# An audio tower on one core: batches' matmul operands padded to 128 partitions, pair counts on VectorE, last second tokens in other banks, a new list of stages

**Profile.** How to read it: one execution, slowest core, us unless ns; L and a number is a source line. 1 busy time by engine, 2 the same in 40 slices (tenths; PEclk the granted TensorE clock), 3 DMA queues, 4 the chain that set the end, 5 groups by cost and what they waited for, 6 DMA issues and landing times.

```text
span 394.1 us, 11137 instructions
## 1 busy us (share of the span) xinstructions
PE 335.6 (85%) x3550; PEld 279.6 (71%) x3550; DVE 273.1 (69%) x846; ACT 210.3 (53%) x599; POOL 180.9 (46%) x205
## 2 busy tenths in 40 slices
PE   6579999996998997323899999999999999999980
PEld 2348687774886775211499999999988888888970
DVE  6864569988987876476378787887665656565650
ACT  2462767765869743300598788798433333333420
POOL 8820003107477786475777775000067275620230
PEclk9955566867769855555999999999999999999996
DMA  6413007062111111014244445222244444433300
GB/s 192 138 39 109 2 22 193 2 169 54 39 37 48 47 44 44 22 44 137 84 137 145 158 141 156 88 82 109 90 162 160 155 163 164 162 136 135 124 23 12
DMA packets 26563, 39.10 MB, mean 99 GB/s; under 512 B 7046, under 2 KB 12022, under 8 KB 26508
## 3 DMA queue, kind: packets, MB, share of 16 engines
q1 hardware_dynamic: 19660, 28.57, 21.8%
q0 software_dynamic: 6848, 9.81, 9.4%
HBM read 11.57 MB, written 6.41 MB: 46 GB/s over the span
## 4 chain that ended last, share of the span: by engine, by line
PE 66%; DVE 18%; ACT 6%; issue 5%; DVEq 1%; DMA 1%; POOLq 0%; SPq 0%; ACTq 0%
PE ps_qk L1511 4%; PE ps_tok L1511 4%; PE ps_qk L1512 3%; PE ps_tok L1512 3%; PE ps_sim L1531 3%; PE ps_sim L1530 3%; PE ps_qk L1513 3%; PE ps_sim L1532 3%; PE ps_tok L1513 3%; DVE wg_sb L1191 3%; PE ps_norm L1531 3%; PE ps_tok L1406 3%; PE ps_qk L1378 3%; PE ps_norm L1530 3%; PE ps_norm L1532 3%
## 5 line engine op out<-in xcount | busy, mean ns | idle before, releaser
L625 POOL DMA_INDIRECT out<-row x47 | 46.2, 984 | 96.2 <-DVE row L1221 55.4
L591 POOL DMA_INDIRECT rows<-row,pos x48 | 60.0, 1250 | 25.8 <-issue 15.7
L843 ACT ACTIVATE wqkv_sb<-ps_tok 128x512 f16<-128x512 f32 x60 | 35.6, 597 | 43.6 <-PE ps_tok L1513 43.5
L843 ACT ACTIVATE wqkv_sb<-ps_qk 128x512 f16<-128x512 f32 x61 | 36.2, 597 | 35.1 <-PE ps_qk L1513 34.4
L602 POOL DMA_INDIRECT row<-rows,gidx x47 | 44.8, 952 | 17.2 <-issue 13.6
L1191 DVE SCALAR_TENSOR_TENSOR wg_sb<-ps_tok,wqkv_sb 128x512 f16<-128x512 f32 x60 | 39.3, 688 | 16.5 <-ACT wqkv_sb L843 10.3
L1191 DVE SCALAR_TENSOR_TENSOR wg_sb<-ps_qk,wqkv_sb 128x512 f16<-128x512 f32 x61 | 40.0, 687 | 13.6 <-ACT wqkv_sb L843 6.7
L1530 PE MATMUL ps_norm<-w2h,wqkv_sb 128*128 x244 | 44.5, 219 | 0.7 <-DVE wg_sb L1191 0.7
L1532 PE MATMUL ps_norm<-w2h,wg_sb 128*128 x244 | 44.4, 219 | 0.0
L1531 PE MATMUL ps_norm<-w2l,wqkv_sb 128*128 x244 | 44.4, 219 | 0.0
L1531 PE MATMUL ps_sim<-w2l,wqkv_sb 128*128 x240 | 43.7, 219 | 0.0
(11 more groups left out here) (291 smaller groups left out, 918.9 us busy)
## 6 DMA issues: line engine op xcount, KB each, us to landing
wraw<-w1s SPq DMA_DIRECT2D x75, 256.0 KB
wraw<-in_L_ffn_W SPq DMA_DIRECT2D x8, 256.0 KB, 3.9
wraw<-in_L_ffn_W SPq DMA_DIRECT2D x4, 512.0 KB, 7.6
w1row<-in_L_ffn_W SPq DMA_DIRECT2D x4, 512.0 KB, 9.6
wqkv_sb<-in_L_attn_w_qkv SPq DMA_DIRECT2D x1, 768.0 KB, 5.3
rows<-row,pos POOLq DMA_INDIRECT x48, 3.4
row<-rows,gidx POOLq DMA_INDIRECT x47
out<-row POOLq DMA_INDIRECT x47
```

The lines of the kernel that those rows point to most:

```text
L591: pool.indirect_dma_start(rows, bass.IndirectOffsetOnAxis(ap=pos[:, b, j:j + 1], axis=0), row[0:TOK, NT * b + j, :], None).then_inc(sent, 16)
L625: pool.indirect_dma_start(out_rows, bass.IndirectOffsetOnAxis(ap=row[0:n, t, DEST:DEST + 1].bitcast(U32), axis=0), row[0:n, t, 0:D], None, ...
L843: act.activation(hhi[:, u % 3, at], HPS[u % 2][:, at], ACT.Relu).then_inc(h_high, 1)
```

**Starting point.**

- time, median of 3 runs: 396.02 us (393.74 to 401.97)
- the profiled execution: 395.8 us
- its span in the profile: 394.1 us
- TensorE (PE) busy: 335.6 us (85%)
- VectorE (DVE) busy: 273.1 us (69%)
- ScalarE (ACT) busy: 210.3 us (53%)
- GpSimd (POOL) busy: 180.9 us (46%)

**Reference program.**

```python
# x: (8, 32, 750)
x_diff = concat([0, xt[:, 1:] - xt[:, :-1]], axis=1)          # xt: (8, 750, 32)
x_emb = einsum('btc,dc->btd', x_diff, W_ve) + b_ve            # D = 128
x_smooth = (ewma(x_emb) + flip(ewma(flip(x_emb)))) * 0.5      # alpha 0.1
h = einsum('btd,ed->bte', x_smooth, W_lin) + b_lin
# attention over the channels: 8 heads of 64
xn = l2norm(layernorm(h)) * sqrt(128) * gamma
q, k, v = split(xn @ w_qkv)                                   # (b, h, 64, n)
attn = softmax(einsum('bhdn,bhen->bhde', l2norm(q) * exp(temperature), l2norm(k)) * 8)
h = h + merge(einsum('bhde,bhen->bhdn', attn, v)) @ w_out
# experts: the best 2 of 8 for each of the 6000 tokens, F = 512
xf = layernorm(h)
probs = softmax(xf @ Wr + br); vals, idx = top_k(probs, 2)
h = h + sum_e cw[:, e] * (relu(xf @ W1[e] + b1[e]) @ W2[e] + b2[e])
```

**Change tried.** The operands of the batches' matmuls get 128 partitions instead of 33 or 97. The rows past the used ones are zeroed once, on GpSimd and VectorE, and the matmuls contract over all of them. The running count of tokens per pair leaves TensorE (`RUNNING`, `counts`): VectorE sums the mask over a batch's six tiles per partition and adds it up in `msum` (bf16), and one matmul with ones brings the sum over partitions into `RANK`. The second tokens of the last batch go to the two banks of `ps_qk`. `WARM` goes from 24 to 20, the warm-up matmuls stand ahead of the wait for the tables and write `ps_norm`. `ORDER` is another list of the same stages; waits on `consts` are renumbered.

```diff
-WARM = 24
+WARM = 20
-CONSTS = 18
+CONSTS = 32
...
-        ik = sb("ik", [KA, 2 * KA])
-        qk_w = sb("qk_w", [KA, 2 * HD])
+        ik = sb("ik", [128, 2 * KA])
+        qk_w = sb("qk_w", [128, 2 * HD])
...
-        SR = sb("SR", [KS, B, T])
-        R = sb("R", [KS, 2, NC2])
+        SR = sb("SR", [128, B, T])
+        R = sb("R", [128, 2, NC2])
...
-        g_sb = sb("g_sb", [KS, 2, 2, KA], BF16)
+        g_sb = sb("g_sb", [128, 2, 2, KA], BF16)
...
-        qk_parts = sb("qk_parts", [KS, 3, 2 * HD], BF16)
-        k_sb = sb("k_sb", [KA, 2, HD])
-        prod = sb("prod", [KA, 2, 2 * HD])
+        qk_parts = sb("qk_parts", [128, 3, 2 * HD], BF16)
+        k_sb = sb("k_sb", [128, 2, HD])
+        prod = sb("prod", [128, 2, 2 * HD])
...
-        counts = sb("counts", [1, B, NP])
+        msum = sb("msum", [TOK, B + 1, NP], BF16)
+        mrow = sb("mrow", [TOK, NP])
...
-        TOK2 = ps_tok2[0:TOK, :, 0:3 * NC2].rearrange("p a (j n) -> p a j n", n=NC2)
+        tok2 = [(ps_qk if b == B - 1 else ps_tok2)[0:TOK, :, 0:3 * NC2].rearrange("p a (j n) -> p a j n", n=NC2)
+                for b in range(B)]
...
             const(pool.memset(SR[32:64, 0, :], 1.0))
+            const(pool.memset(SR[64:128, 0, :], 0.0))
...
-            const(pool.memset(g_sb[32:64, :, :, :], 0.0))
-            const(pool.memset(qk_parts[32:64, :, :], 0.0))
-            const(pool.memset(R[32:64, :, :], 0.0))
-            const(pool.memset(SR[32:64, 1:3, :], 1.0))
-            const(pool.memset(attn[:, :, :, :], 0.0))
-            const(pool.memset(SR[32:64, 3:5, :], 1.0))
-            const(pool.memset(SR[32:64, 5:8, :], 1.0))
+            const(pool.memset(g_sb[:, :, :, :], 0.0))
+            const(pool.memset(qk_parts[:, :, :], 0.0))
+            const(pool.memset(R[:, :, :], 0.0))
+            const(pool.memset(prod[:, :, :], 0.0))
+            for b in range(1, B):
+                const(pool.memset(SR[32:64, b, :], 1.0))
+                const(pool.memset(SR[64:128, b, :], 0.0))
+                if b == 2:
+                    const(pool.memset(attn[:, :, :, :], 0.0))
             const(pool.memset(onesb[:, :], 1.0))
+            const(pool.memset(msum[:, 0, :], 0.0))
...
             for g in range(2):
                 step(dve, dve.memset(diff[:, g, 0:1], 0.0))
+            for area in (ik[:, :], qk_w[:, :], k_sb[:, :, :]):
+                step(dve, dve.memset(area, 0.0))
...
                 step(dve, dve.tensor_reduce(sums[:, 0, :], exl[:, b % 2], AX, ALU.add))
+                dve.wait_ge(done["top2"], b + 1)
+                dve.tensor_reduce(mrow[:, :], mask[:, b % 2].rearrange("p j e -> p e j"), AX, ALU.add)
...
+                dve.tensor_tensor(msum[:, b + 1, :], mrow[:, :], msum[:, b, :], ALU.add).then_inc(counted, 1)
...
                 dve.wait_ge(done["rank"], b + 1)
-                dve.tensor_copy(counts[:, b, :], RUNNING).then_inc(counted, 1)
...
-                    last = pe.matmul(TOKS[:, j, :], lhsT=SR[0:KA, b, TOK * j:TOK * j + TOK], rhs=ik[:, :],
+                    last = pe.matmul(TOKS[:, j, :], lhsT=SR[:, b, TOK * j:TOK * j + TOK], rhs=ik[:, :],
...
-                    pe.matmul(NQ[:, p:p + 1], lhsT=prod[:, b % 2, 128 * p:128 * p + 128], rhs=ones[0:KA, 0:1],
+                    pe.matmul(NQ[:, p:p + 1], lhsT=prod[:, b % 2, 128 * p:128 * p + 128], rhs=ones[:, 0:1],
...
-                    last = pe.matmul(NK[64 * i:64 * i + 64, :], lhsT=ones[0:KA, 0:64], rhs=kp[:, i], start=True, stop=True)
+                    last = pe.matmul(NK[64 * i:64 * i + 64, :], lhsT=ones[:, 0:64], rhs=kp[:, i], start=True, stop=True)
...
-                if b >= 1:
+                if b == B - 1:
+                    pe.wait_ge(done["copy_u"], B)
+                    pe.wait_ge(done["prods"], 2 * B)
+                elif b >= 1:
                     pe.wait_ge(done["norm2"], b)
                     pe.wait_ge(done["square"], b)
                     pe.wait_ge(done["copy_c"], b)
...
-                for j in range(NT):
-                    pe.matmul(RUNNING, lhsT=onesb[0:TOK, 0:1], rhs=mask[:, b % 2, j, :], start=(j == 0),
-                              stop=(b == 0 and j == NT - 1))
-                if b:
-                    pe.matmul(RUNNING, lhsT=ones[0:1, 0:1], rhs=counts[:, b - 1, :], start=False, stop=True)
                 pe.matmul(RANK, lhsT=tri[0:TOK, 0:TOK], rhs=mask[:, b % 2], start=True, stop=False)
-                if b:
-                    pe.matmul(RANK, lhsT=ones[0:1, 0:TOK],
-                              rhs=counts[:, b - 1:b, :].to_broadcast((1, NT, NP)), start=False, stop=False)
...
-                          start=False, stop=True).then_inc(done["rank"], 1)
+                          start=False, stop=False)
+                pe.matmul(RANK, lhsT=onesb[0:TOK, 0:TOK],
+                          rhs=msum[:, b:b + 1, :].to_broadcast((TOK, NT, NP)), start=False,
+                          stop=True).then_inc(done["rank"], 1)
...
-            pe.matmul(COUNT, lhsT=ones[0:1, :], rhs=counts[:, B - 1, :], start=True, stop=True).then_inc(counts_ps, 1)
+            pe.matmul(COUNT, lhsT=onesb[0:TOK, :], rhs=msum[:, B, :], start=True, stop=True).then_inc(counts_ps, 1)
...
+            for _ in range(WARM):
+                pe.matmul(ps_norm[:, :], lhsT=ident16[:, :], rhs=w2h[:, 0:512], start=True, stop=True)
+            turn_x(0)
             pe.wait_ge(table_ready, 3)
-            for _ in range(WARM):
-                pe.matmul(HPS[1][:, 0:512], lhsT=ident16[:, :], rhs=w2h[:, 0:512], start=True, stop=True)
-            turn_x(0)
             hidden(0)
```

More of the change, by code:

```diff
@@ L92 @@
 ORDER = """
[L93 to L117, removed]
@@ L118 @@
-var2.7 copy_c.7 rho2.7 norm2.7 top2.7 exp_logits.7 rank.7 scatter.6 shares.7 place.7 scatter.7
+smooth_a.0 tokens.0 copy_s.0 var.0 rho.0 qk_high.0 kappa.0 qk_split.0 gram.0 copy_gram.0 gram_rest.0
+gram_mid.0 gram_low.0 turn.0 shift_w.0 tokens.1 smooth_b.0 qk.0 high_w.0 copy_s.1 copy_turn.0 copy_k.0 var.1
+sim.0 rho.1 low_w.0 kappa.1 rest.0 gram.1 copy_gram.1 prods.0 gram_rest.1 norms.0 clamp.0 gram_mid.1 roots.0
+tokens.2 gram_low.1 qk.1 copy_s.2 high_w.1 scores.0 copy_k.1 var.2 rho.2 turn.1 prods.1 kappa.2 sim.1 exps.0
@@ new lines @@
+norms.1 copy_turn.1 gram.2 copy_gram.2 probs.0 gram_rest.2 clamp.1 union.0 gram_mid.2 roots.1 copy_u.0 low_w.1
+tokens.3 gram_low.2 copy_s.3 turn.2 var.3 copy_turn.2 px.0 copy_px.0 qk.2 tokens2.0 scores.1 rho.3 copy_k.2
+kappa.3 prods.2 exps.1 gram.3 copy_gram.3 square.0 sim.2 gram_rest.3 probs.1 tokens.4 gram_mid.3 copy_s.4
+copy_c.0 norms.2 shift_w.1 union.1 var2.0 gram_low.3 var.4 clamp.2 rho2.0 rho.4 norm2.0 top2.0 turn.3 copy_u.1
+roots.2 qk.3 px.1 copy_turn.3 exp_logits.0 copy_k.3 kappa.4 gram.4 copy_px.1 scores.2 copy_gram.4 gram_rest.4
@@ new lines @@
+shift_w.2 prods.3 high_w.2 tokens2.1 low_w.2 exps.2 tokens.5 norms.3 copy_s.5 probs.2 gram_mid.4 rank.0
+union.2 var.5 clamp.3 square.1 gram_low.4 place.0 rho.5 shares.0 var2.1 sim.3 roots.3 copy_u.2 qk.4 copy_c.1
+scores.3 rho2.1 px.2 copy_k.4 norm2.1 shift_w.3 shift_w.4 kappa.5 gram.5 prods.4 copy_px.2 tokens2.2
+copy_gram.5 gram_rest.5 tokens.6 top2.1 exps.3 rank.1 scatter.0 probs.3 square.2 norms.4 var2.2 exp_logits.1
+union.3 copy_s.6 gram_mid.5 copy_c.2 var.6 place.1 rho2.2 norm2.2 rho.6 high_w.3 shares.1 gram_low.5 turn.4
@@ new lines @@
+clamp.4 copy_u.3 sim.4 roots.4 qk.5 top2.2 kappa.6 copy_k.5 px.3 scores.4 prods.5 copy_turn.4 turn.5 low_w.3
+copy_px.3 copy_turn.5 rank.2 tokens2.3 gram.6 exps.4 copy_gram.6 scatter.1 probs.4 gram_rest.6 square.3
+place.2 norms.5 tokens.7 var2.3 gram_mid.6 exp_logits.2 shares.2 union.4 copy_c.3 rho2.3 clamp.5 copy_s.7
+var.7 norm2.3 sim.5 copy_u.4 gram_low.6 roots.5 turn.6 px.4 qk.6 copy_px.4 copy_turn.6 top2.3 scores.5
+exp_logits.3 copy_k.6 prods.6 rho.7 rank.3 exps.5 kappa.7 probs.5 tokens2.4 place.3 gram.7 square.4 norms.6
@@ new lines @@
+copy_gram.7 var2.4 copy_c.4 union.5 rho2.4 shares.3 gram_rest.7 gram_mid.7 norm2.4 copy_u.5 sim.6 px.5 clamp.6
+gram_low.7 roots.6 copy_px.5 top2.4 qk.7 high_w.4 rank.4 exp_logits.4 tokens2.5 copy_k.7 scores.6 scatter.2
+exps.6 prods.7 square.5 norms.7 shares.4 probs.6 union.6 sim.7 copy_c.5 var2.5 place.4 clamp.7 rho2.5 norm2.5
+copy_u.6 top2.5 roots.7 scores.7 px.6 copy_px.6 exp_logits.5 rank.5 shares.5 place.5 exps.7 probs.7 tokens2.6
+square.6 copy_c.6 var2.6 union.7 rho2.6 low_w.4 scatter.3 scatter.4 norm2.6 turn.7 top2.6 copy_u.7 px.7
@@ L119 @@
+exp_logits.6 shares.6 copy_turn.7 copy_px.7 rank.6 tokens2.7 scatter.5 place.6 square.7 copy_c.7 var2.7 rho2.7
+scatter.6 norm2.7 top2.7 exp_logits.7 rank.7 shares.7 place.7 scatter.7
 """
@@ L309, in audio_tower @@
         COUNT = ps_small[:, 384:384 + NP]
-        RUNNING = ps_small[0:1, 416:416 + NP]
         BEFORE = ps_tok2[0:NB, 1, 256:257]
@@ L388, in audio_tower @@
         qk_rest_ready = sem("qk_rest_ready")
-        qk_rest = prod[:, 0, :]
+        qk_rest = prod[0:KA, 0, :]
         def chained(semaphore):
@@ L642, in _ @@
```

(49 more changed lines are left out.)

**Forecast.** It took TensorE as the bound from 24 to 54 us and VectorE, near 88 us, from 54 to 150. Savings of 10, 8, 4 and 2.5 us less about 2 gave about 23 us: 373 us, range 361 to 387 (8 in 10).

**Outcome.** New time over old: 0.9692, so faster.

The changed kernel takes 383.59 us (median of 4 runs, 381.92 to 385.78) against 396.44 us for the kernel before, in rounds on the same chip: a ratio of 0.9692, 95% interval 0.964 to 0.9744. It is faster by 12.9 us. (Ratios leave out executions that fell into a slower state, while medians are of all executions, so a ratio can differ from the quotient of two medians.)

The account below looks back on a forecast made before the run.

Parts of the forecast that it names:

- Being busy is not enough for the clock; zero rows count: Batches' matmuls: the clock rises only after full-height matmuls; operands padded with zeros should count as a full array.
- 10 us saved up to 54 us: 24 to 54 us: 29.3 us of TensorE work shrink to about 18; waits keep some back, 10 us saved.
- In 54 to 150 us VectorE becomes the bound, 8 us saved: 54 to 150 us: TensorE falls to near 70 us, VectorE becomes the bound near 88, 8 us saved.
- About 4 us in the last ranks and second tokens: 150 to 171 us: about 4 us less, from tokens 3.05 to 1.64 us and a 0.85 us count pair gone per batch.
- the sum: The prediction's adding of savings by stretch, before 193 us: 10, 8, 4 and 2.5 us, against about 2 us of costs.
- The warm-up: 2.5 us: Warm-up before the expert stage, 7.09 us for 24 matmuls: starts earlier and has 20, saving 2.5 us.
- the 23 us: Whole kernel: the forecast gain, about 23 us, because TensorE's clock rises through the batches.
- 18 us booked up to 150 us: Two forecast savings: 10 us in 24 to 54 us and 8 us in 54 to 150 us.

**Why the prediction was right, and where its steps missed.**

**The main cause.** The kernel got 12.9 us faster (396.44 to 383.59 us, ratio 0.9692, 0.964 to 0.9744), mainly because the batches' matmuls, padded with zero rows to 128 partitions, run at the high clock for much longer. With the matmuls alone put back to 33 and 97 rows, and fills, list, counts and warm-up kept, the kernel took 393.33 us (ratio 0.9937, 0.9876 to 0.9998): about 9.7 us of the gain gone. The granted clock between 54 and 150 us was 0.84 in the changed kernel, 0.71 with the rows put back, and 0.73 before; the mean clock of a whole execution was 0.863 or more in all 25 recorded with padding and 0.847 or less in all 31 recorded without. The parts do not add up to the gain: with the counts alone back on TensorE the kernel lost 5.6 us, so what one part brings depends on the others.

**"Being busy is not enough for the clock; zero rows count": right, though padding does not fix when the clock rises.** Before, TensorE was busy for 29.3 of 30 us from 24 to 54 us, at 1.2 GHz. The prediction read that the clock rises once matmuls of full height have come; but there such matmuls already stood from 30.2 to 34.5 us, and the clock stayed at 0.50 until 54 us. In padded kernels it left 0.50 between 27 and 30 us in four traces and between 42 and 45 us in two. In the changed kernel the twelve matmuls of a batch's tokens, at 34.5 us, took 1.52 us; with the counts alone moved back they took 2.79 us at 38.2 us, as much as with 33 rows, although they had 128. What settles this moment stays open. The gain up to there holds even so: the second tokens of batch 0 started at 52.0 to 55.3 us in the six padded traces and at 57.7 and 58.3 us in the two without padding. The gain is not in the matmul itself: at the high clock one matmul of the second tokens took 280 ns with 97 rows before and 281 ns (medians) with 128 after. The Trainium skill, "TensorE: Matmul & The Clock Gate", section "Why this matters for your kernels", says that a single matmul over 32 rows takes the time of one over 128; these rows agree for 97 against 128. The same page, section "What's actually happening", has the clock set by how busy the engine has lately been; by the busy time of these traces that is not enough: TensorE was busy for 29.32 of 30 us at 0.50 before, for 87.13 of 96 us at 0.71 with the rows put back and for 75.47 of 96 us at 0.84 with padding. The measurement decides.

**"10 us saved up to 54 us": half of it came.** The second tokens of batch 0 start 5.6 us earlier (57.7 to 52.1 us). The prediction took nearly the whole stretch at the high clock. The changed kernel is at 0.50 until 27 us and falls back between 42 and 48 us, after a stretch (39 to 42 us) in which VectorE was busy for 2.79 of 3 us and TensorE for 1.08.

**"In 54 to 150 us VectorE becomes the bound, 8 us saved": wrong in kind, and too much.** The prediction had VectorE's total as the limit, 88 us of the 96. From the second tokens of batch 0 to those of batch 7 the time fell from 99.0 to 94.8 us, by 4.2. TensorE's busy time did fall, by 13.8 us to 75.5 (near 70 was forecast), and VectorE is busy for 85.8 of 96 us; but VectorE's total is not what binds. With the counts back on TensorE VectorE was busy for 3.4 us less in that stretch, and the kernel took 389.24 us, 5.6 us more. What binds is a chain that alternates between the engines. Where it stalls on VectorE, TensorE runs dry, its clock falls, and the work behind it is slow: 2.61 us of work in the 9 us up to 84 us, then 12.0 us in 12 us at 0.50. Those stalls are VectorE operations held by GpSimd's weight subtractions: with these cut to one column the clock from 84 to 96 us was 1.00 and the kernel took 378.41 us, 5.2 us less. How much of that is the stalls themselves and how much the clock was not tried apart. The kernel before had such stalls too: beside a subtraction at 93.06 us a VectorE operation took 2.30 us, TensorE was busy for 0.53 of 3 us, and the clock was 0.50 until 102 us. The Trainium skill, "SBUF — State Buffer", section "SBUF: two separate sides", says that VectorE operations with two SBUF inputs and a GpSimd operation take turns at one pair of ports, one blocking the other for its whole length. The two held operations (1.96 and 2.31 us, each with two inputs in SBUF) fit that: each ends within 0.02 us of the subtraction beside it. One in the kernel before, a conversion of 125 x 12 numbers with a single input, took 2.17 us beside the subtraction at 67.85 us and ended within 0.03 us of it too, so two inputs are not what all the held operations share.

**"About 4 us in the last ranks and second tokens": 2.7 us.** The last `place` is 12.5 us earlier after the second tokens of batch 7 were 9.8 us earlier. The sum booked 0.85 us for the count matmul pair of each batch; in all eight batches the counts' matmuls were 8.5 us of TensorE work on TensorE and 2.5 us with the sums on VectorE, 0.75 us less per batch. The other banks for the last second tokens can bring nothing in this list: `rank.6` stands ahead of them, and it needs `norm2.6` itself, the wait that the new banks avoid. That is read from the list, not tried.

**The scatters were missing from the sum.** GpSimd issues 48 of them, one every 1.49 us. Before, six of them came after the last positions were written and the last started 10.3 us behind; after the change nine came, and the last started 14.6 us behind. So of 12.5 us only 9.1 reached the first gather. With six more scatters the kernel took 391.75 us, 8.2 us more, though the batches ended at the same time. Time won at the very end of the batches would now be lost in that queue; time won earlier is not, as the queue then starts earlier: without the subtractions the last positions were written 3.7 us earlier and the first gather came 6.5 us earlier.

**"The warm-up: 2.5 us": 2.0 won, 1.1 given back.** From first gather to first expert matmul went from 8.4 to 6.4 us. But the warm-up ends at 177.4 us and the rows come 3.4 us later; TensorE's clock was at 0.50 when the expert stage began, from 181.85 to 184 us, and that stage took 202.25 us where it had taken 201.15 (end of the span less start of its first matmul). With the subtractions cut to one column the clock was 1.00 at its start, and the stage took 201.1 us.

So the direction, the main mechanism and the time within its range held; the 23 us were nearly double the measured 13. The failed step, 18 us booked up to 150 us, is that the high clock was taken to hold through the batches, with VectorE's total as the next limit and the end of the batches as the only gate of the expert stage; measured were 5.6 and 4.2 us, a clock of 0.50 from 84 to 96 us behind a stall, and 3.4 us lost to the scatters. The new list by itself is not shown to matter: with the old one the changed kernel took 385.18 us, 1.6 us more, which is within the uncertainty.

**What to carry to other kernels.**

Where TensorE is busy all the time and its granted clock still reads 0.50, look at the height of the operands: zero rows up to 128 partitions cost nothing per matmul (280 and 281 ns) and brought the clock up, though not at a moment that one trace can tell: judge it by long stretches and by several executions. Once the clock is up, short dry spells of TensorE are dearer than they look, as the work behind them runs at the low level: find what holds the other engine, also from the side. And before a stage is made faster, see what else gates the next one; here a queue of scatters took back a fourth of what the batches had won (3.4 of 12.5 us).

**What the runs showed that I had not expected.**

GpSimd's operations on large tiles stretch small VectorE operations from 0.2 to 2.3 us: the pair on `attn` (0.87 us for both before, at 60.7 us) took 4.75 us at 55.3 us in the changed kernel, beside two subtractions at 54.90 and 57.44 us.

GpSimd pauses for 3.1 to 3.2 us between the third and the fourth scatter of batch 6 in all eight traces (3.14 us before, 3.15 after, 3.21 without the subtractions). The profile names no releaser, and in the changed kernel it lies on the chain that ended last; its cause stays open.
